# Edge stages of a four-layer graph network: TensorE's steps announced by a drain in place of the last matmul

**Trace summary.** The page is one execution under the profiler, slowest core; times in us unless marked ns, Lnnn a source line. Parts: engine busy times, 40 slices in busy tenths (PEclk is TensorE's granted clock), DMA queues, the critical chain, the costliest instruction groups (busy, mean ns, idle before and its releaser), DMA issues. The chain is left out here.

```text
span 7536.5 us, 88606 instructions
## 1 busy us (share of the span) xinstructions
PE 3928.0 (52%) x18736; PEld 3150.9 (42%) x18737; DVE 3409.1 (45%) x9520; ACT 1610.1 (21%) x3735; POOL 3863.9 (51%) x3751
## 2 busy tenths in 40 slices
PE   4555645564555555555767435556233323365554
PEld 2455434443445345433445335545223223344443
DVE  4554534453445354553444255554233423454442
ACT  3233222331232222222333212222000000021110
POOL 3456345534555345534554234441666466548884
PEclk6766767776776666776788655555555555565556
DMA  5444344424444344434443322220311111156664
GB/s 176 140 140 143 96 131 136 139 83 137 135 142 126 97 137 141 135 93 133 130 130 86 93 48 58 56 53 16 93 46 46 38 45 46 36 104 105 105 106 74
DMA packets 765269, 748.35 MB, mean 99 GB/s; under 512 B 173842, under 2 KB 640803, under 8 KB 764579
## 3 DMA queue, kind: packets, MB, share of 16 engines
q0 software_dynamic: 199680, 383.63, 21.0%
q1 hardware_dynamic: 542530, 350.18, 16.1%
q10 hardware_dynamic: 22752, 11.28, 0.5%
HBM read 653.35 MB, written 91.27 MB: 99 GB/s over the span
## 5 line engine op out<-in xcount | busy, mean ns | idle before, releaser
L605 POOL DMA_INDIRECT kvconv<-kv_tab,src_all x1664 | 1604.5, 964 | 1656.8 <-DVE msgconv L1051 877.9
L605 POOL DMA_INDIRECT rowsg_<-h_tab,src_all x832 | 796.0, 957 | 612.6 <-issue 242.1
L605 POOL DMA_INDIRECT rows_r<-rel_tab,idx_r x416 | 408.0, 981 | 638.7 <-DVE msg_r L1616 358.5
L2007 POOL DMA_INDIRECT sum_tab<-ysw_,idxw_ x416 | 649.6, 1561 | 140.3 <-issue 105.8
L1051 DVE TENSOR_TENSOR msgconv<-kvconv,sm_attEconv 128x512 f32<-128x512 f32 x416 | 286.4, 689 | 883.0 <-remote 628.3
L605 POOL DMA_INDIRECT kvlast<-kv_tab,src_all x416 | 405.1, 974 | 429.5 <-DVE msglast L1051 220.7
L989 ACT ACTIVATE Sconv<-s8conv 128x512 f32<-128x512 fp8e4 x384 | 241.0, 628 | 929.1 <-remote 603.5
L926 PE MATMUL pQ1conv<-qwinconv,STconv 128*128 128x128 f32 x832 | 189.2, 402 | 269.9 <-DVE prodbconv L1071 172.4
L949 PE MATMUL pA1conv<-Sconv,msgconv 128*128 128x128 f32 x1664 | 296.1, 332 | 41.1 <-issue 40.5
L949 PEld LDWEIGHTS pA1conv<-Sconv,msgconv 128*128 128x128 f32 x1664 | 298.2, 250 | 40.7 <-issue 23.5
L949 PEld LDWEIGHTS pA0conv<-Sconv,msgconv 128*128 128x128 f32 x1664 | 305.5, 258 | 14.7
(11 more groups left out here) (680 smaller groups left out, 9495.9 us busy)
## 6 DMA issues: line engine op xcount, KB each, us to landing
qwinconv<-q_tab SPq DMA_DIRECT2D x1664, 64.0 KB
kvconv<-kv_tab,src_all POOLq DMA_INDIRECT x1664
st8conv<-st_tab SPq DMA_DIRECT2D x52, 512.0 KB
s8conv<-s_tab SPq DMA_DIRECT2D x52, 512.0 KB
qwinlast<-q_tab SPq DMA_DIRECT2D x416, 64.0 KB
hwinw_<-h_tab SPq DMA_DIRECT2D x416, 64.0 KB
srcbw_<-in_src_row SPq DMA_DIRECT2D x104, 256.0 KB
kv_tab<-stageconv_n SPq DMA_DIRECT2D x28, 512.0 KB, 3.0
```

The lines of the kernel that those rows point to most:

```text
L605: nc.gpsimd.indirect_dma_start(rows[:, par * TG + t, :], None, tab, bass.IndirectOffsetOnAxis(ap=idx[:, g * TG + t:g * TG + t + 1], axis=0 ...
L2007: nc.gpsimd.indirect_dma_start(sum_tab[k], bass.IndirectOffsetOnAxis(ap=idx[:, t:t + 1], axis=0), ys[:, t, :], None, compute_op=ALU.add).t ...
```

**Old kernel.**

| | before |
|---|---|
| time, median of 3 (range) | 7525.94 us (7515.05 to 7532.55) |
| the profiled execution | 7538.26 us, span 7536.5 us |
| mean granted TensorE clock | 0.643 |
| PE busy | 3928.0 us (52%) |
| PE weight loads busy | 3150.9 us (42%) |
| VectorE busy | 3409.1 us (45%) |
| ScalarE busy | 1610.1 us (21%) |
| GpSimd busy | 3863.9 us (51%) |

**Reference program.**

```python
# layer 0, five times
alpha = sum(q[dst] * k[src], -1) / sqrt(HD)          # score of each edge and head
ex = exp(alpha - segment_max(alpha, dst)[dst])
attn = ex / (segment_sum(ex, dst)[dst] + 1e-16)
out = segment_sum(v[src] * attn, dst) + x @ Ws + bs
# layer 1: the same with a leaky score, and the softmax taken per relation and destination
alpha = leaky(sum(cat(x_rel[type, src], x_rel[type, dst]) * a, -1), 0.2)
w = exp(alpha - segment_max(alpha, seg)[seg]) / segment_sum(..., seg)[seg]   # seg = type * N + dst
out = segment_sum(x_rel[type, src] * w, dst)
# layer 2, twice
out = segment_sum((h @ W)[src] * norm, dst) + b
```

**Patch.** A helper issues a drain on TensorE and lets the drain carry the increment. It stands in place of the last matmul's increment at every step of the softmax (six a group), at the scores and sums of the first four convolutions and of the relational pass, at its degrees, and at the sums of the plain convolutions. The scores and sums of the last convolution (`deg` is given there) keep the old way, while its softmax has the new one. The weighted scatter and the stages on nodes are as before.

```diff
+    def done_by(pe, name):
+        nc.tensor.drain().then_inc(sem(name), 1)
...
+        def step_done(pe, b, tag, name, last):
+            done_by(pe, tag + name)
...
-            nc.tensor.matmul(pM[0:C, 256:384], b["B"][:, :, 0], ident[:, :], start=True,
-                             stop=True).then_inc(sem(tag + "rows_ready"), 1)
+            last = nc.tensor.matmul(pM[0:C, 256:384], b["B"][:, :, 0], ident[:, :], start=True, stop=True)
+            step_done(pe, b, tag, "rows_ready", last)
...   (the same for lt, ini_ready and att_turned)
@@ scores and sums of conv_edges
-                        last.then_inc(sem(tag + "qx"), 1)
+                        if deg is None:
+                            done_by(pe, tag + "qx")
+                        else:
+                            last.then_inc(sem(tag + "qx"), 1)
...
-                        last.then_inc(sem(tag + "agg"), 1)
+                        if deg is None:
+                            done_by(pe, tag + "agg")
+                        else:
+                            last.then_inc(sem(tag + "agg"), 1)
```

More of the change, by code:

```diff
@@ L460, in softmax_weights, with tails_to_rows @@
             link.done()
+        def step_done(pe, b, tag, name, last):
+            done_by(pe, tag + name)
         def turn_alpha(pe, b, tag, par, G, pM):
             pe.wait_ge(sem(tag + "alpha"), (G + 1) * QG)
-            nc.tensor.transpose(pM[:, 0:128], b["alpha"][:, par, :, :].rearrange("p h t -> p (h t)"),
-                                ident[:, :]).then_inc(sem(tag + "lt"), 1)
-        def tails_to_rows(b, tag, pM):
+            last = nc.tensor.transpose(pM[:, 0:128], b["alpha"][:, par, :, :].rearrange("p h t -> p (h t)"), ident[:, :])
+            step_done(pe, b, tag, "lt", last)
+        def tails_to_rows(pe, b, tag, pM):
             C = b["C"]
             nc.tensor.matmul(pM[0:C, 128:256], b["F"][:, :, P - 1], ident[:, :], start=True, stop=True)
-            nc.tensor.matmul(pM[0:C, 256:384], b["B"][:, :, 0], ident[:, :], start=True,
-                             stop=True).then_inc(sem(tag + "rows_ready"), 1)
+            last = nc.tensor.matmul(pM[0:C, 256:384], b["B"][:, :, 0], ident[:, :], start=True, stop=True)
+            step_done(pe, b, tag, "rows_ready", last)
         def turn_tails(pe, b, tag, G, pM):
             pe.wait_ge(sem(tag + "tails_ready"), G + 1)
-            tails_to_rows(b, tag, pM)
+            tails_to_rows(pe, b, tag, pM)
         def turn_sum_tails(pe, b, tag, G, pM):
@@ L489, in turn_carries @@
             nc.tensor.matmul(pM[:, 384:384 + C], b["ini_row"][:, 0, :], ident[0:C, 0:C], start=True, stop=True)
-            nc.tensor.matmul(pM[:, 384 + C:384 + 2 * C], b["ini_row"][:, 1, :], ident[0:C, 0:C], start=True,
-                             stop=True).then_inc(sem(tag + "ini_ready"), 1)
+            last = nc.tensor.matmul(pM[:, 384 + C:384 + 2 * C], b["ini_row"][:, 1, :], ident[0:C, 0:C], start=True,
+                                    stop=True)
+            step_done(pe, b, tag, "ini_ready", last)
         def copy_alpha(act, b, tag, G, pM):
@@ L508, in turn_weights @@
             nc.tensor.matmul(pX[:, 128:128 + C], head_sel[:, :], b["factor"][:, :], start=True, stop=True)
-            nc.tensor.transpose(pX[:, 0:128], b["ex"][:, :], ident[:, :]).then_inc(sem(tag + "att_turned"), 1)
+            last = nc.tensor.transpose(pX[:, 0:128], b["ex"][:, :], ident[:, :])
+            step_done(pe, b, tag, "att_turned", last)
         def copy_weights(act, b, tag, par, G, pX):
@@ L1478, in degrees @@
                                                     stop=True)
-                        last.then_inc(sem(tag + "by_node"), 1)
+                        done_by(pe, tag + "by_node")
                         for b in range(NB):
```

**Effect.** The edit cost 5.2% of the run time.

The kernel became slower: 7916.34 us (median of 8, 7907.7 to 7939.8) against 7528.13 us for the kernel before (median of 8), a ratio of 1.0519 with a 95% interval of 1.0506 to 1.0532. The profiled execution took 7908.92 us, with a span of 7907.1 us and a mean granted clock of 0.604 (0.643 before).

The account below looks back on a forecast made before the run. The prediction took a loop of waits, not a full engine, to bound the convolutions. 7526 - 480 (stalls removed) + 140 (drains on the path) gave 7186, stated as 7190 us, 6930 to 7600 in 8 of 10 cases.

Parts of the forecast that it names:

- What bounds the kernel: In the convolutions no engine is full; GpSimd waits 877.9 us for the weighing, which stalls 628.3 us in 95 stalls.
- A drain sends it in time: On TensorE, increments stick when it goes idle and drains free them: 440 us gained, plus 40 us in the relational pass.
- The price of a drain: Some 1,700 TensorE drains block weight-load overlap, 0.2 to 0.3 us each, 300 to 500 us, about 140 on the path.
- The other side: The late increments' cause holds TensorE's drains just as long; stalls stay, 140 us come on top, 7665 us; slower 0.22.
- Where it acts: Gain in convolutions' stalls and 40 us in the relational pass; plain convolutions stay with GpSimd's gathers and change little.

**Why the prediction was wrong.**

The forecast was 7190 us, in a range of 6930 to 7600, with 0.72 on faster. The measured time is 7916 us against 7528, 5.2% slower. The main cause is that a drain stops TensorE's sequencer until the completion of the array's work has arrived, at some 1,700 places where the matmul's own increment let it run on: with the increments put back on the matmuls and the drains left in place without one, the kernel still took 7961 us. Ahead of the 416 sums of the first four convolutions TensorE was idle for 7.8 us in all, and now for 500.7.

- **What bounds the kernel: right as far as the runs show.** The prediction had a loop of waits: GpSimd waits for VectorE's weighing of the messages, the weighing stalls for some 6.6 us at a time, and these stalls are TensorE's steps being told of late. With only two of the 13 groups gathered, the idle time ahead of the weighing fell from 883.0 to 127.1 us, and the kernel before took 5560.5 us. That run also took most of GpSimd's work away, so it doesn't say what the loop alone is worth.
- **"A drain sends it in time": the step that failed.** The prediction took the increment for stuck because TensorE goes idle behind it, and a drain for the remedy; it set 480 us of gain on this. The completion itself is late, and the drain waits for it like everyone else: 341 of 1717 drains ended more than 0.6 us behind their last matmul, 1.51 ms in all, and the idle time ahead of the weighing is 936.4 us where it was 883.0. Nothing was gained. What goes with the lateness is GpSimd's gathering, not TensorE's idleness: a third of the drains were late by over 0.3 us while GpSimd gathered (248 of 747), and one of 547 with its last gather over 2 us back. With 11 of the 13 groups of gathers left out, TensorE in the kernel after was still idle for 1034 of the 2840 us of the first four convolutions, and only 9 of their 1144 drains were over 0.6 us late.
- **The price of a drain: mis-sized.** The prediction had 0.2 to 0.3 us each, for the next weight load that can't overlap, and 140 us of it on the path; the loss is 388 us with no gain to set against it. It left out the sequencer, which reads TensorE's program and feeds the array. In this kernel the sequencer loads four offsets into registers and passes its waits while the last step's matmuls run; behind a drain that lies bare, 0.82 us ahead of the sums and 0.32 us ahead of the scores. With the offsets loaded ahead of the scores' drain, the 0.82 us shrank to 0.32 and the kernel took 7844 us, 73 us less. With two groups of 13 gathered, and 20 late drains in place of 341, the drains cost 705 us, from 5560.5 to 6265.3 us. In the relational pass 287 drains cost 114.9 us with all gathers and 114.0 us with few, 0.40 us each, at a granted clock that the drains moved only from 0.52 to 0.51. It had no term for the clock either: in the first four convolutions the granted clock fell from 0.70 to 0.62, and the same matmuls were busy 301 us longer.
- **The other side: its sign and its step came true, its size didn't.** The prediction's way to slower was a cause that holds a drain just as long, so that TensorE stops behind it, at 7665 us. The drains were held, and the kernel was 251 us slower than that; with few gathers, and 20 late drains in place of 341, the drains still cost 705 us, so a held drain isn't the whole of the price. It had been given a chance of 0.22.
- **Where it acts: right for the plain convolutions, wrong for the relational pass.** The prediction had the plain convolutions paced by GpSimd and nearly unchanged, and they became 6.7 us longer. The relational pass was given 40 us of gain and became 114.9 us longer. The fifth convolution, where only the softmax's 78 drains are new, became 17.1 us longer.

What stays open is how the 233.5 us of the first four convolutions divide between the bare work of the sequencer, the late completions that now stop it, and the clock. Undoing the scores' drains in these and the relational pass gave 71 us and undoing the sums' 91 us, while the bare work behind them is 0.82 and 0.32 us; so the bare work alone doesn't price them. That the late completions are passed from the drain undone to the drain that is left (338 and 367 late ones, against 341, after 520 drains were taken out) fits, but no run removed the lateness and kept the gathers. The clock may be a large part: TensorE's idle time in these convolutions didn't grow, 1477 us before and 1409 after (the 500.7 us ahead of the sums came in place of idle time elsewhere), and all that grew is the matmuls' busy time; of the 3328 matmul records of the sums 1431 took over 0.35 us before and 2279 after. Of the 705 us with few gathers, 270 us are such busy time. The lower clock is itself a consequence of the drains, as nothing else was changed, but no run held it fixed.

**What to carry to other kernels.**

In this kernel an explicit drain on TensorE wasn't another way to announce a step: it closed the sequencer, and what that used to do under running matmuls (register loads, waits) lay bare behind it, 0.82 us where offsets had to be loaded and 0.32 us where not. Where increments seem to come late, first look whether the engine's work or its announcement is late; a drain can tell them apart, and a run of the kernel with most of the suspected neighbour's work left out (here GpSimd's gathers) settles more than a remedy. If a drain must stay, load what the next step needs ahead of it; here that gave back 73 us. And compare whole idle times: the name that the profile gives a stall changed with the way the step was announced, while the stall stayed.

**What the runs showed of the hardware that wasn't expected.**

- While GpSimd issues indirect gathers, a third of the steps of TensorE that a drain closes (248 of 747) complete late, by 0.3 us to over 20 us, though the modelled ends of their matmuls are prompt; with GpSimd's last gather over 2 us back it is 1 of 547. With 11 of the 13 groups of gathers left out it is 14 of 20 against 2 of 1690. What in a gather holds them is open.
- The lateness isn't tied to who asks for the completion. Increments of matmuls show it (in the kernel before, VectorE and ScalarE started 7 and 5 us behind the matmuls that they waited for), drains with an increment (341 of 1717 over 0.6 us late) and drains without one (353 of 1717).
- In the relational pass the kernel lost 0.40 us for each of 287 drains (114.9 and 114.0 us), whether 30 of them were over 0.6 us late or one.
- Leaving out 11 of 13 groups of gathers took 1968 us off the kernel before (7528.7 to 5560.5 us). How much of that is the lateness and how much the gathers' own pace can't be told from that run.
